# 42 chunks of sender rows fetched row by row instead of 30, with byte addresses loaded 16 at a time

### What does this kernel compute?

```python
h = features @ W_lin.T
basis = gaussian_smearing(edge_distances)
ef = shifted_softplus(basis @ Wf1 + bf1) @ Wf2 + bf2
messages = h[senders] * ef
agg = jax.ops.segment_sum(messages, receivers, num_segments=N_NODES)
return shifted_softplus(agg @ Wm1 + bm1) @ Wm2 + bm2
# outside, for each layer: x = layernorm(x + layer(x))
```

### What does the change do?

The number of chunks by rows rises from 30 to 42 (18 in layer 0, 24 in layer 1), and layer 0's on SP, layer 1's on both engines, begin with the first pair. VectorE multiplies the sender numbers by 512 once, so that the registers hold byte addresses into a flat view of the table. Up to 16 addresses are loaded by one instruction, and SP loads those of the next pair ahead of the row DMAs of this one. `basis` holds four halves and is loaded and stored for four halves at a time, by half as many DMAs; layer 1's embedding is read into the same tile, so its first loads wait until layer 0 has read its last basis, and TensorE's first layer-1 filter that this concerns waits for the units' rows.

```diff
+ROW_BYTES = 4 * P
...
-    row_halves = [Rows(0, "sp", 3, 16, 22, 12, halves),
-                  Rows(0, "act", 2, 16, 32, 8, halves),
-                  Rows(1, "sp", 3, 16, 18, 15, halves),
-                  Rows(1, "act", 2, 16, 20, 13, halves)]
+    row_halves = [Rows(0, "sp", 3, 0, 16, 16, halves),
+                  Rows(0, "act", 2, 16, 26, 10, halves),
+                  Rows(1, "sp", 3, 0, 16, 16, halves),
+                  Rows(1, "act", 2, 0, 16, 16, halves)]
...
-    basis = sb("basis", [P, 2, HALF])
+    basis = sb("basis", [P, 4, HALF])
...
-    emb_in = sb("emb_in", [2 * BESSEL, 2, HALF])
+    emb_in = basis[0:2 * BESSEL]
...
-    def fetch_rows(eng, engine_type, r, table, some, k):
+    def load_places(engine_type, r, some, k):
         if len(some) == 0:
-            return
-        if some[0] == 0:
-            wait(eng, s_placed[r], k - 1)
+            return []
         pair, column = r.place(k)
-        for first in range(some[0], some[-1] + 1, 7):
-            now = range(first, min(first + 7, some[-1] + 1))
-            _, numbers_now = nc.values_load_multi_w_load_instructions(
-                src_i[pair:pair + 1, column + now[0]:column + now[-1] + 1],
-                engines=[engine_type], min_val=0, max_val=nodes - 1, skip_runtime_bounds_check_because="senders are nodes")
-            for i, number in zip(now, numbers_now):
-                eng.dma_start(by_rows[r.engine][i:i + 1, k % 2, :], table[bass.ds(number, 1), :])\
-                    .then_inc(d_by_rows[r][k % 2], 16)
+        _, places = nc.values_load_multi_w_load_instructions(
+            src_i[pair:pair + 1, column + some[0]:column + some[-1] + 1],
+            engines=[engine_type], min_val=0, max_val=(nodes - 1) * ROW_BYTES,
+            skip_runtime_bounds_check_because="senders are nodes")
+        return list(zip(some, places))
+
+    def fetch_rows(eng, r, table, rows_at, k):
+
+        flat = table.bitcast(U8).rearrange("(a n) c -> a (n c)", a=1)
+        for i, place in rows_at:
+            if i == 0:
+                wait(eng, s_placed[r], k - 1)
+            eng.dma_start(by_rows[r.engine][i:i + 1, k % 2, :].bitcast(U8),
+                          flat[:, bass.ds(place, ROW_BYTES)]).then_inc(d_by_rows[r][k % 2], 16)
...
+                    now = ahead.pop(n, None)
+                    if now is None:
+                        now = load_places(mybir.EngineType.SP, r, some, k)
+                    if n + 2 < halves:
+                        k_next, some_next = r.of_pair(n + 2)
+                        ahead[n + 2] = load_places(mybir.EngineType.SP, r, some_next, k_next)
+                    fetch_rows(sp, r, table, now, k)
...
+        load_basis(0)
+        load_basis(1)
+        for m in range(iterations):
+            store_embedding(m)
+            own_rows(0, m * SLOTS, h_dram)
+            load_basis(m + 2)
+            if m == 1:
+                load_layer1_weights()
+            own_rows(0, m * SLOTS + 2, h_dram)
...
+        sp.wait_ge(L0["filt1"], halves)
+        load_embedding(0)
+        load_embedding(1)
         store_units(units, s_rows, v_dram, table_rows, s_table)
...
+        for m in range(iterations):
+            own_rows(1, m * SLOTS, v_dram)
+            load_embedding(m + 2)
+            own_rows(1, m * SLOTS + 2, v_dram)
...
-                    fetch_rows(act, mybir.EngineType.Activation, r, table,
-                               rows[half:] if h.parity else rows[:half], k)
+                    if h.parity == 0:
+                        held[r] = load_places(mybir.EngineType.Activation, r, rows, k)
+                    fetch_rows(act, r, table, held[r][half:] if h.parity else held[r][:half], k)
...
+            if b.rel == 0:
+                pe.wait_ge(s_rows, len(units))
...
+        v.tensor_scalar(src_i[:], src_f, float(ROW_BYTES), None, ALU.mult).then_inc(s_places, 1)
```

More of the change, by code:

```diff
@@ L27 @@
 I16 = mybir.dt.int16
+U8 = mybir.dt.uint8
 ALU = mybir.AluOpType
@@ L65, with __init__ @@
 class Counter:
-    def __init__(self, eng=None, it=0, start=0):
-        self.eng, self.it, self.known, self.start = eng, it, {}, start
+    def __init__(self, eng=None, it=0, start=0, group=SLOTS):
+        self.eng, self.it, self.known, self.start, self.group = eng, it, {}, start, group
     def value(self, scale, offset):
@@ L85, in __init__ @@
         self.slot, self.pair_slot, self.parity = rel % SLOTS, rel // 2 % 2, rel % 2
+        self.four, self.in_four = rel // SLOTS % 2, rel // 2 % 4
     def real(self):
@@ L94, in number, with four_uses @@
     def number(self, scale=1, plus=0):
-        return self.counter.value(SLOTS * scale, self.rel * scale + plus)
+        return self.counter.value(self.counter.group * scale, self.rel * scale + plus)
     def upto(self, back=0):
-        return self.counter.value(SLOTS, self.rel + 1 - back)
+        return self.counter.value(self.counter.group, self.rel + 1 - back)
     def pair_upto(self, back=0):
[L103 to L110, removed]
+        return self.counter.value(self.counter.group // 2, self.rel // 2 + 1 - back)
+    def four_uses(self, scale):
+        return self.counter.value(self.counter.group // (2 * SLOTS) * scale,
+                                  (self.rel // (2 * SLOTS) + 1) * scale)
 def wait(eng, sem, value):
@@ L123, in all_halves, with for_halves @@
         step(Half(n, count))
-def for_halves(eng, iterations, step, behind, alone=()):
+def for_halves(eng, iterations, step, behind, alone=(), group=SLOTS):
     count = iterations * SLOTS
-    written = sorted(set(range(min(2, iterations))) | set(alone))
+    whole = count // group
+    written = set(range(min(2, whole))) | {a * SLOTS // group for a in alone}
+    written = sorted(written | ({whole} if count % group else set()))
     for n, here in enumerate(written):
-        for i in range(here * SLOTS, (here + 1) * SLOTS):
+        for i in range(here * group, min((here + 1) * group, count)):
             step(Half(i, count))
-        end = (written + [iterations])[n + 1]
+        end = (written + [whole])[n + 1]
         if end > here + 1:
             with eng.Fori(here + 1, end) as it:
-                counter = Counter(eng, it, here + 1)
-                for s in range(SLOTS):
+                counter = Counter(eng, it, here + 1, group)
+                for s in range(group):
                     step(Half(s, count, counter))
@@ L381, in build @@
     s_blocks = sem("s_blocks")
+    s_places = sem("s_places")
     s_dve = sem("s_dve")
@@ L608, in _ @@
                 .then_inc(d_bparts, 16)
-        wt_halves = edge_weight.rearrange("(n e) -> n e", e=HALF)
+        wt_fours = edge_weight.rearrange("(m a s e) -> m s a e", a=2, s=2, e=HALF)
+        near_fours = near_dram.rearrange("(m a s) e -> m s a e", a=2, s=2)
+        emb_fours = emb_dram.rearrange("(m a) (s k) e -> m s k a e", a=2, s=2)
+        ahead = {}
         def own_rows(layer, n, table):
@@ L617, in own_rows @@
                     if n == r.start:
-                        sp.wait_ge(d_rows[0], 16)
+                        sp.wait_ge(s_places, 1)
                         if layer == 0:
@@ L623, in own_rows @@
                             sp.wait_ge(s_table, 16 * len(units))
-                    fetch_rows(sp, mybir.EngineType.SP, r, table, some, k)
+                    now = ahead.pop(n, None)
[5 more added lines that the diff above has]
+                    fetch_rows(sp, r, table, now, k)
         def load_layer1_weights():
@@ L645, in load_layer1_weights, with load_basis @@
             sp.dma_start(W_out_in[0:MUL, 1, :], W_out0[MUL:2 * MUL, :]).then_inc(d_up, 16)
-        def move_basis(h):
-            if h.parity:
+        def load_basis(m):
+            if m >= iterations:
                 return
[L650 to L676, removed]
@@ new lines, in load_basis @@
+            q, slots = m % 2, slice(m % 2 * 2, m % 2 * 2 + 2)
+            wait(sp, d_emb[q], m // 2 * 32)
+            wait(sp, L0["filt1"], (m - 1) * SLOTS)
+            for s in range(2):
+                first = s * SPREAD
+                sp.dma_start(basis[first:first + RADIAL, slots, :],
+                             wt_fours[m, s].rearrange("(o a) e -> o a e", o=1)
+                             .broadcast_to([RADIAL, 2, HALF])).then_inc(L0["r_in"][q], 16)
+                sp.dma_start(basis[first + RADIAL:first + ROWS, slots, :],
+                             near_fours[m, s].rearrange("(o a) e -> o a e", o=1)
+                             .broadcast_to([BESSEL, 2, HALF])).then_inc(L0["r_in"][q], 16)
@@ L677, in _, with store_embedding @@
+        def store_embedding(m):
+            q, slots = m % 2, slice(m % 2 * 2, m % 2 * 2 + 2)
+            sp.wait_ge(L0["basis"], 2 * (m + 1))
+            for s in range(2):
+                sp.dma_start(emb_fours[m, s],
+                             basis[s * SPREAD + RADIAL:s * SPREAD + ROWS, slots, :])\
+                    .then_inc(d_emb[q], 16)
         sp.wait_ge(s_const, 8)
         sp.wait_ge(d_near, 16)
```

(43 more changed lines are left out.)

### What did one profiled run look like?

How to read it: one execution, slowest core, us unless ns; L and a number is a source line. 1 busy time by engine, 2 the same in 40 slices (tenths; PEclk the granted TensorE clock), 3 DMA queues, 4 the chain that set the end, 5 groups by cost and what they waited for, 6 DMA issues and landing times.

```text
span 2005.2 us, 42268 instructions
## 1 busy us (share of the span) xinstructions
PE 1651.5 (82%) x10118; PEld 1227.6 (61%) x10118; DVE 1400.4 (70%) x3184; ACT 646.6 (32%) x981; POOL 1465.8 (73%) x1577
## 2 busy tenths in 40 slices
PE   4778777888788878788878888788888998889897
PEld 4666565666556656566645666566666666666666
DVE  4696555756566667666757767777777787877797
ACT  3554444444444444444351111121121121211221
POOL 5777777777777777777737777777777777777774
PEclk8787878878888888988879889999888888988898
DMA  7333332333333333323412222222222222222232
GB/s 196 106 81 83 83 82 82 82 82 82 87 83 82 82 82 81 83 81 83 123 40 57 59 59 59 59 59 59 58 59 59 58 59 59 59 58 59 57 100 56
DMA packets 106271, 151.22 MB, mean 75 GB/s; under 512 B 37308, under 2 KB 66406, under 8 KB 105918
## 3 DMA queue, kind: packets, MB, share of 16 engines
q0 software_dynamic: 49568, 100.88, 20.0%
q1 hardware_dynamic: 52784, 44.68, 7.6%
q10 hardware_dynamic: 3664, 2.87, 0.5%
HBM read 135.07 MB, written 13.21 MB: 74 GB/s over the span
## 4 chain that ended last, share of the span: by engine, by line
POOL 51%; issue 21%; SPq 17%; PE 5%; DVE 2%; DMA 2%; ACT 1%; ACTq 0%; DVEq 0%
POOL sent L565 51%; SPq L469 9%; SPq L465 7%; PE bank L991 1%; DMA sent<-up_table,senders 1%; SPq L686 1%; PE bank L1046 1%; PE bank L1052 0%; DMA radial_embedding<-basis 0%; DMA x_sb<-in_x 0%; PE bank L1064 0%; PE bank L1166 0%; PE bank L975 0%; PE bank L1080 0%; DMA basis<-near_lengths 0%
## 5 line engine op out<-in xcount | busy, mean ns | idle before, releaser
L565 POOL DMA_INDIRECT sent<-up_table,senders x765 | 721.8, 944 | 262.9 <-issue 229.7
L565 POOL DMA_INDIRECT sent<-h_table,senders x769 | 726.0, 944 | 255.8 <-issue 233.4
L991 PEld LDWEIGHTS bank<-onehot,msg 128*128 128x128 f32 x4692 | 635.3, 215 | 243.3 <-DVE msg L1420 126.3
L991 PE MATMUL bank<-onehot,msg 128*128 128x128 f32 x4692 | 714.5, 309 | 76.3 <-DVE msg L1420 76.1
L975 PE MATMUL bank<-Wf_sb,hid 128*128 128x128 f32 x1568 | 261.1, 319 | 170.7 <-DVE msg L1385 168.9
L975 PEld LDWEIGHTS bank<-Wf_sb,hid 128*128 128x128 f32 x1568 | 228.6, 224 | 196.8 <-DVE msg L1385 193.6
L1385 DVE TENSOR_TENSOR msg<-bank,sent 128x512 f32<-128x512 f32 x196 | 135.4, 691 | 291.5 <-issue 244.9
L1335 DVE TENSOR_TENSOR onehot<-relT,bank 128x512 f32<-128x512 f32 x392 | 265.7, 678 | 8.2 <-PE bank L991 7.9
L1401 DVE TENSOR_TENSOR dots<-sent,bank 128x384 f32<-128x384 f32 x196 | 108.6, 554 | 151.1 <-DMA sent<-up_table,senders 144.3
L796 ACT ACTIVATE soft<-soft 128x512 f32<-128x512 f32 x196 | 122.1, 623 | 219.3 <-DVE soft L1355 178.0
L1348 DVE TENSOR_TENSOR sums<-sums,bank 128x128 f32 (+1 forms) x392 | 135.6, 346 | 77.8 <-PE bank L991 71.2
(11 more groups left out here) (145 smaller groups left out, 1480.6 us busy)
## 6 DMA issues: line engine op xcount, KB each, us to landing
basis<-in_edge_weight SPq DMA_DIRECT2D x196, 100.0 KB
by_rows_sp<-up_table SPq DMA_DIRECT2D x1152, 0.5 KB
by_rows_sp<-h_table SPq DMA_DIRECT2D x1024, 0.5 KB
by_rows_act<-up_table ACTq DMA_DIRECT2D x1024, 0.5 KB
sent<-h_table,senders POOLq DMA_INDIRECT x769
sent<-up_table,senders POOLq DMA_INDIRECT x765
by_rows_act<-h_table ACTq DMA_DIRECT2D x640, 0.5 KB
basis<-near_lengths SPq DMA_DIRECT2D x196, 16.0 KB
```

Of the source, the lines that this page charges most:

```text
L565: pool.indirect_dma_start(sent[:, n % SLOTS, j, :], None, table, bass.IndirectOffsetOnAxis(pick, 0))\
L991: last = t_.matmul(ps[:, k, :], msg[:, p, j, k * P:(k + 1) * P], onehot[:, p, j, :], start=(j == 0), stop=(j == some - 1))
```

### What were the times without the change?

| | before |
|---|---|
| median of three runs | 2009.49 us (2007.43 to 2014.4) |
| the profiled execution | 2007.64 us, span 2005.2 us |
| mean granted TensorE clock | 0.868 of full speed |
| busy: TensorE / VectorE / ScalarE / GpSimd | 82% / 70% / 32% / 73% |
| gathers by GpSimd, layer 0 / layer 1 | 769 / 765, 944 ns each |
| rows issued by SP, layer 0 / layer 1 | 1024 / 1152 |
| rows issued by ScalarE, layer 0 / layer 1 | 640 / 1024 |
| chain that ended last | GpSimd's gathers 51%, "issue" 21%, SP's queue 17% |

### What was expected?

GpSimd's gathers, one each 1.25 us, were taken to bound the kernel: 12 fewer save 15.0 us, so 2009.5 - 15.0 = 1994.5, plus about a microsecond for the multiplication. Predicted 1995 us, range 1988 to 2014.

### Faster or slower?

Run time went down by 0.75%.

| | before | after |
|---|---|---|
| median | 2009.41 us (2007.43 to 2014.4, 4 runs) | 1994.93 us (1992.86 to 1997.59, 4 runs) |
| ratio | | 0.9925, 95% interval 0.9903 to 0.9947 |
| span of the profiled execution | 2005.2 us | 1991.1 us |
| mean granted TensorE clock | 0.868 | 0.866 |
| chain that ended last | GpSimd's gathers 51%, issue 21%, SP's queue 17% | GpSimd's gathers 62%, issue 22%, SP's queue 3% |

The change makes the kernel faster by 14.5 us (10.6 to 19.5 by the interval).

What follows compares the result with a forecast made beforehand.

Steps and rivals of the forecast that it cites:

- GpSimd bounds the kernel at 1.25 us a gather, and 12 fewer are worth 15.0 us: GpSimd's gathers in both layers: one each 1.25 us without a break; 12 of 1534 taken away save 15.0 us.
- SP, close to GpSimd's pace before, only has to keep up: SP's moved work must fit below GpSimd's new pace, 19.5 us a group of four halves in layer 0, 19.3 in layer 1.
- A byte address brings a row from 0.42 to about 0.34 us: SP's rows: byte addresses drop each row's register arithmetic, so a row nears the 0.34 us spacing of a plain transfer.
- A load of 16 addresses takes 2.6 us, and SP 18.1 us for four halves: SP in layer 0, per group: rows 10.9, wide transfers 2.0 and two loads at 2.6 us each 5.2, together 18.1 us.
- It fits even if the early load hides nothing: SP in layer 0: its 18.1 us a group stays below GpSimd's 19.5 us even without any hiding by the early load.
- The way to 2050 us: rows at 0.42 us and loads that stop SP: Layer 0 runs at SP's 20.6 us a group, 1.1 us over GpSimd's, 49 times: about 2050 us; slower given 0.18.
- About a microsecond for the multiplication ahead of the first row load: At the start, the multiplication ahead of the first row load adds about a microsecond to the 1994.5 us.

### Why was the prediction right, and where a step missed?

The main cause of the 14.5 us is the count of GpSimd's gathers, 1522 in place of 1534, in a kernel whose length is for the most part that engine's row of gathers at 1.25 us each. Both profiles show 320 or 321 gathers in 400 us in the middle of either layer. From the first to the last gather of a layer the profiled executions became 6.7 and 8.4 us shorter, for five and seven gathers fewer, which are 6.25 and 8.75 us at that pace. Part of that agreement is chance. The kernel before had 4.7 us of stalls that the one after hardly has, which adds to the difference; and a gather took 946 ns in the profile after against 944 ns before, about 3 us in all, which takes from it.

With everything of the change kept but the old 30 chunks, the kernel took 2003.01 us (0.9979 of before, 0.9970 to 0.9989). So the 12 chunks alone give 8 us by the medians as they stand (2003.01 less 1994.93) and 11 us by the two ratios (0.9979 and 0.9925), two thirds to three quarters of the gain. The cleanest view of them is between that kernel's profile (of the slowest of its ten runs) and the profile of a kernel that has the whole change but SP's early load; both have 944 ns a gather. From the first to the last gather layer 1 went from 954.00 to 945.36 us, 8.6 us for seven gathers (8.75 at the pace), and layer 0 from 959.06 to 954.94 us, 4.1 us for five (6.25), with one stall of 2.0 us in the second kernel.

- **GpSimd bounds the kernel at 1.25 us a gather, and 12 fewer are worth 15.0 us.** Right in the mechanism, and the forecast of 1995 us met the median of 1994.93 us. The match to a tenth is luck, though. The change's other code alone took 3.6 us off, which the sum had at nothing, and the 12 chunks gave 8 to 11 us where 15.0 were forecast; the intervals of the two ratios don't exclude 15.
- **SP, close to GpSimd's pace before, only has to keep up.** Right as the condition: with the 42 chunks put into the kernel before without the rest of the change, SP took 26.0 us for four halves where GpSimd needs 19.5, GpSimd waited 527 us for messages, and the kernel took 2493.21 us. That SP was close to the pace is a fair reading of the rows (a pair took 9.72 us from store to store, given as 9.8), but it cost nothing while SP issued rows: the three stalls of GpSimd before the change, 4.7 us above its usual 0.3 us gaps, lie at 65, 86 and 1901 us, and SP's rows between 100.8 and 1887.6 us. With the change's other code and the old chunks those stalls are gone, which agrees with its 3.6 us; which part of that code removes them was not tried.
- **A byte address brings a row from 0.42 to about 0.34 us.** Right: 16 rows take 5.14 us with byte addresses and 6.48 us with node numbers, that is 0.33 and 0.42 us a row (less the last issue of 0.23 us, over 15), and the FUSED_REGOPS of every row is gone.
- **A load of 16 addresses takes 2.6 us, and SP 18.1 us for four halves.** This term was mis-sized. It had been stretched in proportion from the shortest load (0.45 us) and the median (1.29 us) of loads of one to seven; the load of 16 took 1.25 us in the median, and SP needs 16.0 us. The error lay on the safe side. The Trainium skill's page "DMA: Bandwidth & Descriptors", in the table of latency and other measured facts, puts the floor of a `tensor_load` at about 600 ns. The trace of before has loads of 450 ns, below it, so the measured figure stands; the loads of 16 took twice the page's floor.
- **It fits even if the early load hides nothing.** Right, and it hides nothing: with each load put right ahead of its own rows, the gap before the rows was 1.39 us against 1.37 us, and the kernel took 1993.77 us in one run.
- **The way to 2050 us: rows at 0.42 us and loads that stop SP.** Both conditions were made true in one kernel, whose registers hold node numbers in place of byte addresses, and it took 1996.92 us. Its SP needed 18.6 us for four halves and not 20.6, mostly since a load is 1.25 us and not 2.6. So the byte address was not what the gain hung on; it is spare time. It may show in one place: early in layer 0, after the loads of layer 1's weights, which hold SP for about 12 us, the kernel with node numbers stalled GpSimd once for 7.75 us, the kernel with byte addresses for 0.8 us at most, or 2.0 us without the early load. That the weights' loads cause the stall was not tried.
- **About a microsecond for the multiplication ahead of the first row load.** Not borne out as a cause. VectorE's multiplication took 0.68 us, and its later work moved by 0.2 us; the first gather came 1.6 us later, but only 0.5 us later in the kernel without the early load, which multiplies as well. What moves the start was not tried apart.

What may eat part of the 15 us at the end can be read, though it was not tried apart. Two of the chunks that now go by rows belong to half 194 of 196. GpSimd is through with its last gather sooner, but the last messages don't follow as fast. Before, the last gather and the last write of messages, in the timeline:

```profile
1985.11 0.95 POOL L565 DMA_INDIRECT sent<-up_table,senders  x1 [0.30 <-issue]
...
1991.02 0.29 DVE L1420 TENSOR_TENSOR msg<-bank,dot 128x128 f32<-128x128 f32 x1
```

And after:

```profile
1970.06 0.95 POOL L573 DMA_INDIRECT sent<-up_table,senders  x1 [0.30 <-issue]
...
1978.21 0.28 DVE L1447 TENSOR_TENSOR msg<-bank,dot 128x128 f32<-128x128 f32 x1
```

The lag grew from 5.9 to 8.2 us. The whole stretch behind the last gather went from 20.1 to 21.0 us, and to 22.4 us in the kernel without the early load.

### What carries over to other kernels?

When one engine runs without a break at a fixed price a piece, taking pieces from it is worth at most about that price (here 8 to 11 us of the 15 counted), and only up to the point where the engine that gets them falls behind; so first add up the receiver's work per period, loads and register arithmetic included, and compare it with the bottleneck's period. With a receiver at 16.0 us of 19.5 this kernel became 0.75% faster, and with the same chunks and a receiver at 26.0 it became 24% slower. Spare time on the receiver may also pay where its other duties come in bursts, and pieces taken from the very end of the work may give back less than their price; both are read from the timelines here and were not tried.

### What did the runs show of the hardware?

- A load of registers has no price per value that could be stretched. On SP in layer 0, loads of 16 took 1.26 us in the median; with the change's other code and the old chunks, where they were of 12 and eight, 1.03 us with a least of 0.78; but before the change, when they were of seven and five, 1.32 us. In layer 1 of that kernel with the old chunks, where most loads are of 15, the median was 3.37 us, against 1.23 us for the loads of 16 of the kernel after. The loads of 16 all begin at a multiple of 16 values and most of those of 15 don't; whether that is the reason was not tried.
- A load of 16 registers stops SP's stream for its whole time, even if only instructions much further on use them: the gap before the next row was 1.37 us with the load a pair ahead of its use and 1.39 us without.
- A dynamic row address that needs no arithmetic costs no more than a plain transfer: 0.33 us from one 512-byte row to the next, against 0.34 us between the basis transfers of before. The DMAs themselves are no shorter (228 ns in both); what goes is the register instruction and the time around it, 0.09 us a row, of which the FUSED_REGOPS record shows 37 ns.
- An indirect gather of 128 rows took 943 to 946 ns of GpSimd in the mean of either layer in all of these profiles, that of the kernel that took 2493 us too, with 0.3 us between two where nothing else held it. The Trainium skill's "DMA: Bandwidth & Descriptors", in the same table, gives about 1 us to the first byte on GpSimd's path and puts it down to the work of emitting descriptors. That is a latency and not a busy time; the trace's 0.94 us is near it in size.
